# Two rounding steps of a quantised tail: from VectorE to ScalarE

## The chip, the cores and the metric

The kernel runs on one core of a Trainium2 chip. The metric is the time of one execution in device microseconds (us). The engines of the core are TensorE (PE in the profile; PEld is its weight load), VectorE (DVE), ScalarE (ACT), GpSimd (POOL) and SyncE (SP). Each works off its own queue in order, and they wait for each other by semaphores.

## The reference, cut to what matters

Four layers are computed one after the other, each x = x + ffn(cond(x)). x has the shape (4, 512, 512): 2048 tokens of 512 channels. The change touches the last stretch, in which layers L2 and L3 are done token tile by token tile. Their feed-forward parts are:

```python
def _act_quant(x):                                   # L2, one scale for each token
    scale = 127.0 / jnp.clip(jnp.max(jnp.abs(x), axis=-1, keepdims=True), EPS, None)
    return jnp.clip(jnp.round(x * scale), -128.0, 127.0) / scale
def _bitlinear(x, w, b):                             # _weight_quant: -1, 0, 1 times one mean
    return jnp.einsum('bsd,hd->bsh', _act_quant(x), _weight_quant(w)) + b
h = jax.nn.gelu(_bitlinear(x, w1, b1), approximate=False)      # 512 -> 2048
L2 = _bitlinear(h, w2, b2)                                     # 2048 -> 512
...
gate = _mx_linear(x, w_gate)                         # L3: blocks of 32 share a power of two
up = _mx_linear(x, w_up)                             # 512 -> 2048
L3 = _mx_linear(jax.nn.silu(gate) * up, w_down)      # 2048 -> 512
```

The input z of each layer's feed-forward part is sigmoid(x) times a ratio that is known beforehand (`ratios`). Rounding to an integer is done by adding and taking away MAGIC = 1.5 x 2^23 in float32.

## The kernel before, in words

The part before the tail (layers L0 and L1, and the quantised weights of L2 and L3) is not touched. The tail starts when all of it is added up (`s_x` at `ALLX`). It works on sixteen tiles of 128 tokens in a software pipeline of five stages, which `passes` writes out: pass t runs stage A for tile t+1, B for tile t, C for t-1, D for t-2 and E for t-3. Passes -1 to 2 and 13 to 18 are written out, those from 3 to 12 run in a loop of two passes each. In a pass, each engine has a queue whose order `body` fixes by hand.

- **A** takes z of L2 (`z2T`, GpSimd and ScalarE), turns it on TensorE into bank `bz_t`, and rounds it to whole numbers `qz`. This is `quantise_z` on VectorE: the largest magnitude (L610), the scale (L611 to L613), z times scale plus MAGIC into `tq` (L614), and minus MAGIC, at most 127, into `qz` (L616). TensorE turns `qz` (`s_t3`), ScalarE copies it to `qzT` (L757).
- **B** multiplies `qzT` by w1 in four chunks of 512 hidden channels (L827, banks `bh`). VectorE scales a chunk and adds the bias (L628), ScalarE takes its Gelu (L739), VectorE its largest magnitude (L620). In VectorE's queue `quantise_z` of the next tile stands between the third and the fourth chunk. With the scale of the whole row (L636 to L639), ScalarE multiplies `hh` by it and adds MAGIC, in two halves of 1024 (L754), and VectorE takes MAGIC away, at most 127, into `qh` (L669). TensorE turns `qh`, ScalarE copies it to `qhT` (L764), and TensorE multiplies it by w2 (L883). VectorE adds that to x (L699).
- **C** takes z of L3 and rounds it to a small float format (`z3`, `bz`, `mzi`, `mz8`, `mzb`; VectorE L651 to L664, GpSimd L788 and L792), turned and copied to `mzT` (L760).
- **D** multiplies `mzT` by the gate and up weights, four chunks each (L857 into the one bank `bg`, L861 into the one bank `bu`). ScalarE takes Silu of the gate chunk (L750), VectorE multiplies it by the up chunk (L646, "the `it` product"), then the product is rounded (L673 to L696, GpSimd L795 and L799).
- **E** turns the rounded product, ScalarE copies it to `ibT` (L743), TensorE multiplies it by w_down (L849), VectorE adds that to x (L660).

The order of the queues around the change, in a pass with all stages:

- VectorE: four rounds of L628 and L620 with `quantise_z` ahead of the fourth L628; the row's scale; then for k = 0 to 3 the `it` product, and behind it, for k = 0, stage C's L651 to L657 and stage E's L660; for k = 0 and 1 a half of `qh`; for k = 2 stage C's L664; for k = 1 and 3 a maximum over blocks (L673). Then the rounding of D, and L699.
- ScalarE: Sigmoid work of stages A and C; the switch of the function table to Gelu (L734); four Gelus, with `ibT` copies behind the first and third; the switch to Silu (L745); for k = 0 to 3 Silu (L750), and behind the first two a half of L754; then `qzT`, `mzT`, two halves of `qhT`; the switch to Sigmoid (L766).
- TensorE: the turns of A, the four chunks of B with E's turns between them, w_down, the eight groups of D (each `gT` group waits for the Silu before it, each `uT` group for the `it` product before it, since there is one bank each), the turns of `qz`, `mzb` and `qh`, and w2. The turn of `qh` waits until `qzT` and `mzT` are copied out of the banks that it writes.

Each engine that writes a value and reads it itself waits for its own semaphore between (`own` on VectorE).

Of the kernel before, what the change touches and what calls it, by code (L numbers as in the profile page):

```python
# [22 lines left out]
P = 128  # L23
# [37 lines left out]
def adaln_ffn_kernel(nc, A, out):  # L61
# [242 lines left out]
    ibT = sb("ibT", [P, F // P, P], BF16)  # L304
    bz = [sb(f"bz{u}", [P, D // BLOCK], F32) for u in range(4)]
    bi = [sb(f"bi{u}", [P, F // BLOCK], F32) for u in range(4)]
    magic = sb("magic", [P, 1], F32)
    warm = sb("warm", [P, 3], F32)
    xcol = sb("xcol", [P, C, P], F32)
    assert place[0] <= aux and aux + C * F * 2 + F * 4 <= 229368, (place[0], aux)  # L310
# [7 lines left out]
    def bf(b):  # L318
        return b[:, :].bitcast(BF16)
# [206 lines left out]
    HH = F // 2  # L526
    HT = HH // P
    ALLX = 4 * (NOUT + 4)
    CA, CB, CC = 4, 3, 3

    def passes(engine, body):

# [55 lines left out]

    def tail_dve(v):
        v.wait_ge(s_x, ALLX)  # L590
        v.memset(magic[:, :], MAGIC).then_inc(s_mg, 1)

        def body(t, slot, stages):
            a, i, c, d, e = t + 1, t, t - 1, t - 2, t - 3
# [12 lines left out]
            def quantise_z():  # L607

                v.wait_ge(s_t1, a + 1)
                own_a(v.tensor_reduce(sa[:, 0:1], bz_t[:, :], AX.X, ALU.max, apply_absolute_value=True))  # L610
                own_a(v.tensor_scalar(sa[:, 1:2], sa[:, 0:1], 1e-5, 1.0 / 127.0, ALU.max, ALU.mult))  # L611
                v.tensor_scalar(sa[:, 4:5], sa[:, 1:2], wmean[:, 0:1], None, ALU.mult)
                own_a(v.reciprocal(sa[:, 2:3], sa[:, 1:2]))  # L613
                own_a(v.tensor_scalar(tq[:, :], bz_t[:, :], sa[:, 2:3], MAGIC, ALU.mult, ALU.add))  # L614
                at_least(v, s_t3, a)
                v.tensor_scalar(qz[:, :], tq[:, :], MAGIC, 127.0, ALU.subtract, ALU.min).then_inc(s_qz, 1)  # L616

            def gelu_max(k):
                v.wait_ge(s_ge, HC * i + k + 1)
# [4 lines left out]
            if "B" in stages:  # L624
                for k in range(HC):
                    v.wait_ge(s_hp, HC * i + k + 1)
                    hk = hh[:, k * D:(k + 1) * D]
                    v.scalar_tensor_tensor(hk, bh[k % 2][:, :], sb2[:, 4:5], b1b[:, k * D:(k + 1) * D], ALU.mult, ALU.add).then_inc(s_hv, 1)  # L628
                    if k:
                        gelu_max(k - 1)  # L630
                    if k == 2 and "A" in stages:
                        quantise_z()

                gelu_max(HC - 1)
                v.wait_ge(s_hm, HC * i + HC)
                own_b(v.tensor_reduce(stB[:, 5:6], stB[:, 8:8 + HC], AX.X, ALU.max))  # L636
                own_b(v.tensor_scalar(stB[:, 5:6], stB[:, 5:6], 1e-5, 1.0 / 127.0, ALU.max, ALU.mult))
                v.reciprocal(stB[:, 12:13], stB[:, 5:6]).then_inc(s_hs, 1)
                own_b(v.tensor_scalar(stB[:, 7:8], stB[:, 5:6], wmean[:, 1:2], None, ALU.mult))  # L639
            for k in range(HC):  # L640
                if "D" in stages:
                    if k == 0:
                        at_least(v, s_i8, 2 * d)
                    v.wait_ge(s_sl3, HC * d + k + 1)
                    v.wait_ge(s_up, HC * d + k + 1)
                    v.tensor_tensor(it[:, k * D:(k + 1) * D], sl[k % 2][:, :], bu[:, :], ALU.mult).then_inc(s_gv, 1)  # L646
                if "C" in stages and k == 0:
                    v.wait_ge(s_sg3, c + 1)
                    v.wait_ge(s_t5, c + 1)
                    at_least(v, s_mzi, c)  # L650
                    v.tensor_tensor(z3[:, :], sgk[:, :], bx[:, :], ALU.mult).then_inc(s_z3, 1)  # L651
                    v.wait_ge(s_z3, c + 1)
                    own_c(v.tensor_reduce(bz[0][:, :], blk(z3[:, :]), AX.X, ALU.max, apply_absolute_value=True))
                    own_c(v.tensor_scalar(bz[1][:, :].bitcast(U32), bz[0][:, :].bitcast(U32), EXPONENT, None, ALU.bitwise_and))
                    at_least(v, s_mz, c)
                    own_c(v.tensor_scalar(bz[2][:, :], bz[1][:, :], TINY, 16.0, ALU.max, ALU.mult))
                    v.reciprocal(bz[3][:, :], bz[2][:, :]).then_inc(s_bz, 1)  # L657
                if "E" in stages and k == 0:
                    v.wait_ge(s_op3, e + 1)
                    v.tensor_tensor(tile_x(e), chan(bo), tile_x(e), ALU.add).then_inc(s_yo, 1)  # L660
                if "C" in stages and k == 2:
                    v.wait_ge(s_mzi, c + 1)
                    alone(v, s_passed["dve"])
                    v.tensor_scalar(mz8[:, :], mzi[:, :], 7.5 / 64, -7.5 / 64, ALU.min, ALU.max, saturate=False).then_inc(s_mz8, 1)  # L664
                if "B" in stages and k < 2:
                    part = slice(k * HH, (k + 1) * HH)
                    v.wait_ge(s_ht, 2 * i + k + 1)
                    at_least(v, s_t4, 2 * i)
                    v.tensor_scalar(qh[:, part], hh[:, part], MAGIC, 127.0, ALU.subtract, ALU.min).then_inc(s_qh, 1)  # L669
                if "D" in stages and k % 2:  # L670
                    part, blocks = slice(k // 2 * HH, (k // 2 + 1) * HH), slice(k // 2 * NI // 2, (k // 2 + 1) * NI // 2)
                    v.wait_ge(s_gv, HC * d + k + 1)
                    v.tensor_reduce(bi[0][:, blocks], blk(it[:, part]), AX.X, ALU.max, apply_absolute_value=True).then_inc(s_m3, 1)  # L673
# [29 lines left out]
    def tail_act(act):  # L703
# [14 lines left out]
        def body(t, slot, stages):  # L718
# [16 lines left out]
            for k in range(HC):  # L735
                if "B" in stages:
                    act.wait_ge(s_hv, HC * i + k + 1)
                    hk = hh[:, k * D:(k + 1) * D]
                    act.activation(hk, hk, ACT.Gelu).then_inc(s_ge, 1)  # L739
                if "E" in stages and k in (0, 2):  # L740
                    u = k // 2
                    act.wait_ge(s_t8, 2 * e + u + 1)
                    act.activation(ibT[:, u * HT:(u + 1) * HT, :].rearrange("p c t -> p (c t)"), bf(bq), ACT.Copy).then_inc(s_e8, 1)  # L743
            if "D" in stages:
                act.activation(warm[:, 1:2], magic[:, 0:1], ACT.Silu)  # L745
            for k in range(HC):
                if "D" in stages:
                    act.wait_ge(s_gp, HC * d + k + 1)
                    at_least(act, s_gv, HC * d + k - 1)
                    act.activation(sl[k % 2][:, :], bg[:, :], ACT.Silu).then_inc(s_sl3, 1)  # L750
                if "B" in stages and k < 2:
                    part = slice(k * HH, (k + 1) * HH)
                    act.wait_ge(s_hs, i + 1)
                    act.activation(hh[:, part], hh[:, part], ACT.Identity, bias=magic[:, 0:1], scale=stB[:, 12:13]).then_inc(s_ht, 1)  # L754
            if "A" in stages:
                act.wait_ge(s_t3, a + 1)
                act.activation(qzT[:, :, :].rearrange("p c t -> p (c t)"), bf(bq)[:, 0:D], ACT.Copy).then_inc(s_e3, 1)  # L757
# [1558 lines left out]
```

## Time and profile before

| | us |
|---|---|
| median of three runs | 2369.31 |
| lowest, highest | 2369.01, 2370.84 |
| the profiled execution, its own time | 2372.49 |
| its span, first to last instruction | 2370.8 |
| mean granted TensorE clock in it (1 is full) | 0.887 |

The rows of the next section come from that one profiled execution. Times of day in them are microseconds from its span's start. A row of a timeline reads: start, duration, engine, line, operation, output and inputs, how many merged, and in brackets the idle time of the engine before it and what ended it. The granted clock is 1.00 at 2.4 GHz and 0.50 at 1.2 GHz; means between them are mixtures.

### The profile page before, as it was taken

The page shows a single profiled execution, that of the slowest core. Times are in us where ns is not written, and L with a number is a line of the kernel's source. Part 1 is how long each engine was busy: PE and PEld are TensorE (multiplying, and loading weights), DVE is VectorE, ACT ScalarE, POOL GpSimd, SP SyncE. Part 2 cuts the span into 40 slices and gives each one's busy share as a digit, 9 for nine tenths or more (in the row PEclk, how much of TensorE's full clock was granted, in tenths as well). Part 3 has the DMA queues.
Part 4 walks back from the last instruction along what each step waited for, and adds up shares of the span by engine and source line. Part 5 has one row for each costly group of instructions (what it writes and reads, how often), then busy time and mean ns, then how long its engine had stood idle before and what let it go on. Part 6 is the DMA issues. An engine that isn't in the chain of part 4 may idle for free.

```text
span 2370.8 us, 26535 instructions
## 1 busy us (share of the span) xinstructions
PE 1811.0 (76%) x7548; PEld 1186.7 (50%) x7588; DVE 1697.2 (72%) x2863; ACT 1108.3 (47%) x1730; POOL 627.2 (26%) x447
## 2 busy tenths in 40 slices
PE   2112998656899999996978899988876477777775
PEld 1112877545544444443857677776665233333332
DVE  6897885555789999895654457666665388888874
ACT  7786212100477777774412152434212366666652
POOL 0111221445344444453421010010000122222221
PEclk6555999877999999998989899999997699999987
DMA  5643211012698877765310112222423400000000
GB/s 176 214 144 96 67 58 51 8 21 50 189 261 245 226 185 209 206 155 174 120 52 1 43 56 83 73 80 71 114 69 80 112 28 27 27 27 27 18 9 14
DMA packets 211964, 229.10 MB, mean 97 GB/s; under 512 B 64351, under 2 KB 139758, under 8 KB 211712
## 3 DMA queue, kind: packets, MB, share of 16 engines
q1 hardware_dynamic: 191824, 193.89, 26.4%
q0 software_dynamic: 20016, 33.73, 7.2%
q8 instruction: 56, 0.92, 0.2%
q14 instruction: 68, 0.56, 0.1%
HBM read 250.82 MB, written 73.73 MB: 137 GB/s over the span
## 4 chain that ended last, share of the span: by engine, by line
PE 34%; DVE 29%; DMA 13%; ACT 10%; issue 10%; SPq 3%; POOL 1%; ACTq 0%; DVEq 0%; POOLq 0%
PE bank L2193 9%; PE bank L2087 4%; PE bank L2208 4%; PE bank L2101 3%; DMA wq_up<-wo 3%; DMA wt<-in_L_ffn_w_dram 2%; PE bank L883 2%; PE bank L861 2%; DMA zg<-zrow,slot_token 1%; DVE wv L1308 1%; PE bank L808 1%; DVE wo L1314 1%; DVE nf L1169 1%; DVE am L1304 1%; PE bank L2189 1%
## 5 line engine op out<-in xcount | busy, mean ns | idle before, releaser
L2193 PE MATMUL bank<-ring_all,zTs 128*128 x640 | 289.8, 595 | 5.3 <-issue 4.0
L1991 POOL DMA_INDIRECT acc<-oe,slot_token x80 | 140.1, 1752 | 233.4 <-ACT oe L1771 225.7
L2193 PEld LDWEIGHTS bank<-ring_all,zTs 128*128 128x128 f32 x640 | 115.4, 190 | 124.9 <-issue 124.9
L2208 PE MATMUL bank<-ring_all,hTs 128*128 x320 | 150.8, 594 | 0.8 <-DVE hTs L1472 0.8
L2266 PE MATMUL bank<-W0h,Zh 128*128 128x512 f32 x256 | 106.2, 415 | 22.5 <-DVE cwb L1557 12.9
L2266 PE MATMUL bank<-W1h,Zh 128*128 128x512 f32 x256 | 104.3, 407 | 24.8 <-DVE cwb L1557 16.7
L2044 PE MATMUL bank<-ident,sg 128*128 128x128 f32 x64 | 17.7, 432 | 118.4 <-DVE sg L1248 118.4
L2266 PE MATMUL bank<-W0h,Zl 128*128 128x512 f32 x256 | 104.3, 407 | 0.0
L2266 PE MATMUL bank<-W0l,Zh 128*128 128x512 f32 x256 | 104.3, 407 | 0.0
L2266 PE MATMUL bank<-W1h,Zl 128*128 128x512 f32 x256 | 102.6, 401 | 0.0
L2266 PE MATMUL bank<-W1l,Zh 128*128 128x512 f32 x256 | 102.5, 400 | 0.0
L1289 DVE TENSOR_TENSOR XT<-XT,bank 128x512 f32<-128x512 f32 x96 | 62.3, 682 | 55.3 <-PE bank L2101 55.2
L861 PE MATMUL bank<-uT,mzT 128*128 128x512 bf16 x249 | 74.1, 419 | 34.2 <-DVE it L646 33.4
L1984 POOL DMA_INDIRECT zg<-zrow,slot_token x80 | 90.8, 1135 | 32.5 <-issue 22.6
L1915 POOL TENSOR_TENSOR W0l<-raw,W0h 128x1024 fp32r<-128x1024 f32 x18 | 45.0, 2502 | 201.7 <-ACT W0h L1626 193.0
L2087 PE MATMUL bank<-Zh,W1h 128*128 128x512 f32 x192 | 78.8, 410 | 18.7 <-DVE sg L1283 13.9
L1915 POOL TENSOR_TENSOR W1l<-raw,W1h 128x1024 fp32r<-128x1024 f32 x17 | 41.3, 2431 | 190.1 <-ACT W1h L1626 190.1
L1713 ACT ACTIVATE sg<-bank 128x512 f32<-128x512 f32 x48 | 28.3, 589 | 125.1 <-PE bank L2087 124.7
L646 DVE TENSOR_TENSOR it<-sl,bank 128x512 f32<-128x512 f32 x64 | 43.6, 682 | 58.8 <-PE bank L861 51.5
L2087 PE MATMUL bank<-Zh,W0h 128*128 128x512 f32 x192 | 77.4, 403 | 10.7 <-DVE sg L1283 5.3
L1717 ACT ACTIVATE G1h<-sg 128x512 fp32r<-128x512 f32 x24 | 15.2, 631 | 149.8 <-DVE sg L1283 149.8
L857 PE MATMUL bank<-gT,mzT 128*128 128x512 bf16 x256 | 74.6, 419 | 8.5 <-ACT sl L750 8.5
(403 smaller groups left out, 5272.0 us busy)
## 6 DMA issues: line engine op xcount, KB each, us to landing
ring_all<-in_L_ffn_we_dram SPq DMA_DIRECT2D x240, 512.0 KB
wt<-in_L_ffn_w_dram SPq DMA_DIRECT2D x64, 256.0 KB, 3.7
ratios<-ro SPq DMA_DIRECT2D x48, 256.0 KB, 2.5
acc<-zero SPq DMA_DIRECT2D x2, 4096.0 KB, 18.6
back<-acc SPq DMA_DIRECT2D x32, 256.0 KB
r<-ratios SPq DMA_DIRECT2D x32, 256.0 KB, 3.1
raw<-in_L_ffn_ws_dram SPq DMA_DIRECT2D x24, 256.0 KB, 3.5
ek<-fek SPq DMA_DIRECT2D x18, 256.0 KB, 3.3
```

The lines of the kernel that those rows point to most:

```text
L857: mm = pe.matmul(bg[:, :], mzT[:, q, :], gT[:, q, k * D:(k + 1) * D], start=(q == 0), stop=(q == C - 1))
L861: mm = pe.matmul(bu[:, :], mzT[:, q, :], uT[:, q, k * D:(k + 1) * D], start=(q == 0), stop=(q == C - 1))
L883: mm = pe.matmul(bo[:, :], qhT[:, q, :], w2T[:, q, :], start=(q == 0), stop=(q == F // P - 1))
L1289: v.tensor_tensor(xt, xt, obk[d][:, :], ALU.add).then_inc(s_x, 1)
L1915: g.tensor_tensor(W[par][1][:, rows:rows + 2, :], raw[q % 2][:, :, :], W[par][0][:, rows:rows + 2, :].bitcast(F32), ALU.subtract).then_inc ...
L1984: g.indirect_dma_start(out=zg[t % NG][:, :], out_offset=None, in_=zrow, in_offset=bass.IndirectOffsetOnAxis(ap=slot_token[:, t:t + 1], axi ...
L1991: g.indirect_dma_start(out=accs[t % 2], out_offset=bass.IndirectOffsetOnAxis(ap=slot_token[:, t:t + 1], axis=0), in_=oe[t % 3][:, :], in_o ...
L2087: last = pe.matmul(hbk[m][k][:, :], W[par][w][:, c, k * HU + m * P:k * HU + (m + 1) * P], Z[act][:, c, tt * S:(tt + 1) * S], start=(c == 0 ...
L2101: mm = pe.matmul(obk[d][:, :], W[par][w][:, 4 + m, d * P:(d + 1) * P], G[g_par][act][:, m, :], start=(m == 0 and (w, act) == PASSES[0]), s ...
L2193: mm = pe.matmul(hbk[1][t % 2][:, :], zTs[t % 2][:, c, :], weights(c), start=(c == 0), stop=(c == C - 1))
L2208: mm = pe.matmul(obk[1 + t % 2][:, :], hTs[t % 2][:, m, :], weights(C + m), start=(m == 0), stop=(m == 1))
L2266: mm = pe.matmul(quad[i % 4][:, :], Z[act][:, c, ti * P:(ti + 1) * P], W[par][w][:, c, :], start=(c == 0 and (w, act) == PASSES[0]), stop= ...
```

## The change

`tq` and `qz`, and the second half-step of `qh`, are issued on ScalarE. `tq` is now Identity(scale x z + MAGIC), behind the last Gelu and ahead of the switch to Silu; ScalarE waits for its own `tq` and takes MAGIC away into `qz`. `qh` is Identity(hh - MAGIC) in two halves, behind the third and the fourth Silu. The minimum with 127 is left out in both. `magic` gets a second column that holds -MAGIC. VectorE keeps the maxima and the scales; its own-engine count in stage A falls from four to three, and it waits for `s_qz` and `s_qh` where it writes the scale or the row anew.

```diff
     def tail_dve(v):
         v.wait_ge(s_x, ALLX)
-        v.memset(magic[:, :], MAGIC).then_inc(s_mg, 1)
+        v.memset(magic[:, 1:2], -MAGIC)
+        v.memset(magic[:, 0:1], MAGIC).then_inc(s_mg, 1)
...
             def quantise_z():
                 v.wait_ge(s_t1, a + 1)
+                at_least(v, s_qz, a - 1)
...
-                own_a(v.tensor_scalar(tq[:, :], bz_t[:, :], sa[:, 2:3], MAGIC, ALU.mult, ALU.add))
-                at_least(v, s_t3, a)
-                v.tensor_scalar(qz[:, :], tq[:, :], MAGIC, 127.0, ALU.subtract, ALU.min).then_inc(s_qz, 1)
...
                     v.wait_ge(s_hp, HC * i + k + 1)
+                    if k == 0:
+                        at_least(v, s_qh, 2 * i)
...
-                if "B" in stages and k < 2:
-                    part = slice(k * HH, (k + 1) * HH)
-                    v.wait_ge(s_ht, 2 * i + k + 1)
-                    at_least(v, s_t4, 2 * i)
-                    v.tensor_scalar(qh[:, part], hh[:, part], MAGIC, 127.0, ALU.subtract, ALU.min).then_inc(s_qh, 1)
...
     # tail_act, behind the four Gelus
+            if "A" in stages:
+                act.wait_ge(s_ca, CA * a + 3)
+                act.activation(tq[:, :], bz_t[:, :], ACT.Identity, bias=magic[:, 0:1], scale=stA[1 - slot][:, 2:3]).then_inc(s_mg, 1)
+                act.wait_ge(s_mg, a + 2)
+                at_least(act, s_t3, a)
+                act.activation(qz[:, :], tq[:, :], ACT.Identity, bias=magic[:, 1:2]).then_inc(s_qz, 1)
             if "D" in stages:
                 act.activation(warm[:, 1:2], magic[:, 0:1], ACT.Silu)
...
     # in the loop over k, behind Silu and the first half-step of qh
+                if "B" in stages and k >= 2:
+                    part = slice((k - 2) * HH, (k - 1) * HH)
+                    act.wait_ge(s_ht, 2 * i + k - 1)
+                    at_least(act, s_t4, 2 * i)
+                    act.activation(qh[:, part], hh[:, part], ACT.Identity, bias=magic[:, 1:2]).then_inc(s_qh, 1)
```

## Rows read from the trace of the kernel before

**Rows 1.** The page: busy time, share and count of each engine.
```profile
PE 1811.0 (76%) x7548; PEld 1186.7 (50%) x7588; DVE 1697.2 (72%) x2863; ACT 1108.3 (47%) x1730; POOL 627.2 (26%) x447
```

**Rows 2.** Windows, one per pass: length, busy time by engine, then granted clock.
```profile
2072.18:2103.42 31.24, 25.15 (x130) 11.84 (x132) 24.30 (x41) 19.03 (x29) 7.97 (x6) 0.89 0.09 25
2103.42:2132.09 28.67, 22.37 (x129) 10.90 (x132) 24.38 (x41) 19.02 (x29) 8.18 (x6) 1.00 0.10 28
2132.09:2161.75 29.66, 23.47 (x130) 11.40 (x132) 24.35 (x41) 18.91 (x29) 8.17 (x6) 0.94 0.09 26
...
sum 354.87, PE 279.28 PEld 134.86 DVE 292.19 ACT 223.85 POOL 96.00; mean PE 23.27 PEld 11.24 DVE 24.35 ACT 18.65 POOL 8.00
```

**Rows 3.** The chain of waits in the clean pass: start, us, what.
```profile
2107.43 0.76 DVE tq L614
...
2115.19 1.27 DVE qh L669
...
2122.13 1.03 ACT qhT L764
```

**Rows 4.** Timeline of VectorE in the same pass.
```profile
2107.43 0.75 DVE L614 TENSOR_SCALAR tq<-bank,stA 128x512 f32<-128x512 f32 x1
2108.22 0.43 DVE L616 TENSOR_SCALAR qz<-tq 128x512 bf16<-128x512 f32 x1
2108.57 0.74 DVE L628 SCALAR_TENSOR_TENSOR hh<-bank,stA,b1b 128x512 f32<-128x512 f32 x1
...
2116.39 0.67 DVE L646 TENSOR_TENSOR it<-sl,bank 128x512 f32<-128x512 f32 x1
2116.99 0.68 DVE L669 TENSOR_SCALAR qh<-hh 128x1024 bf16<-128x1024 f32 x1
...
2118.72 0.67 DVE L646 TENSOR_TENSOR it<-sl,bank 128x512 f32<-128x512 f32 x1
```

**Rows 5.** Timeline of ScalarE in the same pass.
```profile
2109.34 0.63 ACT L739 ACTIVATE hh<-hh 128x512 f32<-128x512 f32 x1 [2.25 <-DVE hh L628]
2109.99 1.28 ACT L745 ACT_TABLE_LOAD   x1
...
2111.39 0.58 ACT L750 ACTIVATE sl<-bank 128x512 f32<-128x512 f32 x1
2111.87 1.23 ACT L754 ACTIVATE hh<-hh,magic,stB 128x1024 f32<-128x1024 f32 x1
...
2119.06 0.60 ACT L750 ACTIVATE sl<-bank 128x512 f32<-128x512 f32 x1 [3.63 <-PE bank L857]
2120.74 0.60 ACT L757 ACTIVATE qzT<-bank 128x512 bf16<-128x512 bf16 x1 [1.09 <-PE bank L808]
```

**Rows 6.** Timeline of TensorE in the same pass: third and last `uT` group.
```profile
2117.12 1.04 PE L861 MATMUL bank<-uT,mzT 128*128 128x512 bf16 x4 [2.33 <-DVE it L646]
...
2119.45 1.04 PE L861 MATMUL bank<-uT,mzT 128*128 128x512 bf16 x3 [0.43 <-DVE it L646]
```

**Rows 7.** ScalarE's groups by line and shape, 1890 to 2371: total us, mean ns.
```profile
L754 ACT ACTIVATE hh<-hh,magic,stB 128x1024 f32<-128x1024 f32 x28 | 34.4, 1230 | 0.0
...
L764 ACT ACTIVATE qhT<-bank 128x1024 bf16<-128x1024 bf16 x28 | 27.1, 1021 | 2.7 <-PE bank L808 2.4
...
L715 ACT ACTIVATE xcol<-XT,b2c 128x128 f32 x40 | 12.6, 386 | 0.0
```

**Rows 8.** Timeline of VectorE: a wait for its own result.
```profile
2125.01 2.15 DVE L691 TENSOR_SCALAR i<-it 128x1024 fp8e4<-128x1024 f32 x1 [0.17 <-DVE it L683]
```

**Rows 9.** Timeline of TensorE in the next pass: its third `uT` group.
```profile
2145.70 1.53 PE L861 MATMUL bank<-uT,mzT 128*128 128x512 bf16 x4 [2.25 <-DVE it L646]
```

**Rows 10.** Timeline of ScalarE in that pass: last Silu and `qzT`.
```profile
2148.97 0.60 ACT L750 ACTIVATE sl<-bank 128x512 f32<-128x512 f32 x1 [4.89 <-PE bank L857]
2150.41 0.60 ACT L757 ACTIVATE qzT<-bank 128x512 bf16<-128x512 bf16 x1 [0.84 <-PE bank L808]
```

**Rows 11.** Timeline of VectorE in pass 2: the second `it` product.
```profile
1910.07 0.69 DVE L646 TENSOR_TENSOR it<-sl,bank 128x512 f32<-128x512 f32 x1 [0.41 <-PE bank L861]
```

More of the change, by code:

```diff
@@ L306, in adaln_ffn_kernel @@
     bi = [sb(f"bi{u}", [P, F // BLOCK], F32) for u in range(4)]
-    magic = sb("magic", [P, 1], F32)
+    magic = sb("magic", [P, 2], F32)
     warm = sb("warm", [P, 3], F32)
@@ L528, in adaln_ffn_kernel @@
     ALLX = 4 * (NOUT + 4)
-    CA, CB, CC = 4, 3, 3
+    CA, CB, CC = 3, 3, 3
     def passes(engine, body):
```

## The prediction

> **What bounds the kernel now.** The page comes first: TensorE is busy 76% of the span, VectorE 72%, ScalarE 47% [rows 1]. These are means over stages with different limits. The edit lies in the tail alone, so I cut the tail by pass: stretches from one Gelu table switch to the next, twelve of which (t = 3 to 14) hold all five stages. Four take 28.66 to 28.67 us at full granted clock, six take 29.49 to 29.72 at 0.94, and two take 31.16 and 31.24 at 0.89; one row of each kind stands [rows 2]. Of a clean pass TensorE works 22.4 us, VectorE 24.4, ScalarE 19.0: none fills it, so the order of waits decides.
>
> The chain of waits then shows what is. In a clean pass it runs through VectorE's rounding of z (tq), later through its rounding of the inner row (qh), and leaves the pass through ScalarE's copies of the transposes (qzT, qhT) and the second matmul of L2 [rows 3]. Both removed pieces are links of it. The timeline of VectorE [rows 4] shows no idle time in front of the second and third `it` products: it works off qh before them. ScalarE [rows 5] waits 2.25 us for the fourth hidden chunk (L628) and 3.63 us for TensorE in front of its last Silu: two holes, into which the change puts its new work. TensorE stands 2.33 us for the second `it` product [rows 6].
>
> **Price of the four instructions on ScalarE.** None stands in the trace, so I take neighbours [rows 5, 7]. 1024 against 512 columns of such a copy (L764, L757): 1.02 less 0.60 is 0.42 us for 512, or 0.82 ns a column. L754 has the form of the new tq (bias and scale per row) at 1024: 1.23; less 0.42 gives 0.81 us. Bounds: 0.60, a plain 512, and 1.23, twice the columns. L715 has the form of qz and qh (bias only), 128 columns in 0.386: plus 384 and 896 columns of 0.82 ns, 0.70 and 1.12 us. Bounds 0.60 to 0.81, and 1.02 to 1.23. The new qz also waits for its own engine's tq, which no row of ScalarE shows. On VectorE such a wait costs from 0.04 us (L614's 0.75 from 2107.43 ends at 2108.18, L616 waits for it and starts at 2108.22 [rows 4]) to 0.17 [rows 8]; I take 0.10.
>
> In sum ScalarE gets 0.81 + 0.70 + 2 x 1.12 = 3.75 us a pass, and VectorE loses 0.75 + 0.43 + 1.27 + 0.68 = 3.13 [rows 3, 4]. The work gets 0.62 us dearer: over twelve passes 7.4 us more, if ScalarE set the pass (rival 5). The Trainium skill, "ScalarE: Activation LUTs", section "Rules for kernel authors", speaks against the change: adds, minima and multiplies belong on VectorE, which it puts at up to about three times ScalarE's rate for bf16. The rows here show 1.02 to 1.23 us against 0.68 for 1024 columns (f32 in), so they agree in the direction and not in the size. Yet what is laid into a hole costs nothing, and where the holes lie is worked out now.
>
> **Part 1, z.** Without tq and qz, the fourth hidden chunk starts at 2107.43 in place of 2108.57, 1.14 us earlier [rows 4], and the last Gelu at 2108.20 in place of 2109.34 [rows 5]. Behind it the queue now holds tq and qz, then the switch to Silu. An instruction can start 0.10 us before the last ends (L754 after L750, 0.48 us for 0.58). So tq runs 2108.73 to 2109.54, qz 2109.64 to 2110.34, and the switch starts at 2110.36 where it started at 2109.99: Silu, and the first `it` product that waits for it, come **0.37 us later**. With the lower bounds this is 0, with the upper about 1.0. The bank that tq reads is next written behind the transposes of qz, far later, so that costs nothing.
>
> **Part 2, the inner row.** VectorE now goes from L660 straight to the second `it` product: it loses the 1.20 us from 2115.19 [rows 3] to 2116.39, of which 0.37 goes to part 1. So that product starts at 2115.56, and TensorE's third `uT` group at 2116.29 in place of 2117.12 (0.83 gained). The second half of qh lay between this product and the next (0.60 us from its start to its successor's): the third `it` is 1.43 us earlier, and so is the last `uT` group, 2118.02. ScalarE's last Silu waits for the last `gT` group, which follows the third `uT` group at once, so it gains 0.83: 2118.23. The first half of qh lies in the 3.63 us hole ahead of it: 1.12 us, hidden; with no hole it would delay that Silu by as much. The second half stands behind it: 2118.72 to 2119.84, so qzT comes at 2119.74, in place of 2120.74. **That is 1.00 us**, not 1.43, since this qh half now delays qzT. mzT, the qh transposes and qhT are chained behind qzT, and TensorE's second matmul behind qhT; ScalarE's table switch to Sigmoid falls into its next wait. A clean pass thus gains 1.00 us, 0.3 to 1.4 with the bounds.
>
> In passes with a lowered clock the last `gT` and `uT` groups take up to twice as long. The pass from 2132.09 has TensorE at it from 2145.70 [rows 9]. There Silu came at 2148.97 and qzT at 2150.41 [rows 10]. Silu gains the same 0.83, 2148.14; qh and the overlaps behind it take the same 1.51, so qzT comes at 2149.65: 0.76 us.
>
> Pass t = 2 works at half clock already before: its second `it` product waits 0.41 us for TensorE, not for qh [rows 11]; there the removal gives nothing and the 0.37 less some slack, about 0.3 us, is lost. Pass 1 (no Silu stage) should gain the 1.14 of part 1, rounded to 1.1, and pass 15 (no z stage) about 1.1 of the 1.20. Passes -1 and 0 lie under the loading of the weights, passes 16 to 18 hold none of the moved work: nothing.
>
> Sum: 4 x 1.00 + 8 x 0.76 + 1.1 + 1.1 - 0.3 = 12.0 us.
>
> **The clock.** All eight lowered passes have a fall at or shortly behind the stand of 2.3 us in front of the third `uT` group, as the one from 2132.09 has at 2145.70; the clean pass has the same stand [rows 6, 9], so the stand is not the whole condition. After the change it is 2.33 less 1.20, or 1.13 us. The twelve passes take 354.9 us, twelve clean ones would take 344.0: the ten falls (six passes with one, two with two) cost 10.8, or 1.1 each. I expect about half of the eight at this place to go: 4 us. Bounds: all ten go, or four more come, 4.4.
>
> **Forecast.** 12.0 + 4 = 16.0 us. The profiled execution took 2372.49 (span 2370.8 and 1.7 around it), 3.2 above the median; one like it would show 2356.5. Against the median: 2369.3 - 16.0 = **2353.3**.
>
> **The rivals.**
> 1. The clock no longer falls at all: 12 x 1.00 + 1.9 + 10.8 = 24.7, **2345**. For it: half the stand goes. Against: two falls lie elsewhere, and the idle time is partly moved to the wait for qhT.
> 2. ScalarE's new work is dear, at its upper bounds: 0.3 us a clean pass, nothing in the others, 1.2 + 1.9: 3.1 gained, **2366**; half-way to them 2361. For it: seven waits join ScalarE's queue in the loop. Against: most stand behind an instruction that is still running.
> 3. Slower: a second fall per pass. Part 1 lengthens TensorE's wait for the first Silu by 0.37 us, and a fall there would be a further one. A pass with two falls costs 31.2 - 28.7 = 2.5 us; twelve of them 30.4, 19.6 more than the falls of now, against 12.0 gained: **2377**. It decides from the eighth such pass on, if the others keep one fall. For it: two passes show it already. Against: ten don't, and the longest stand is halved. With fewer of them the gain is just given back, within 0.2%.
> 4. The place between the last Gelu and the Silu switch costs more than I think: the additions under the Gelu tables need a switch of their own, 1.28 us [rows 5], or the wait of qz for tq costs as much. Then 0.28 is lost in a clean pass, 0.52 in the others, 0.2 and 1.6 in passes 1 and 2: 1.1 + 4.2 + 1.8 less the 1.1 of pass 15 is 6.0, **2375**. Against it: the same function runs at L715 and L754 under two other sets, with no load of its own. "ScalarE: Activation LUTs" in the Trainium skill, section "Table sets: the hidden batching unit", states that identity is in every set; no run here shows it under Gelu.
> 5. ScalarE becomes the bound, each dearer instruction on the path: 7.4 slower, **2377**. The rule of the skill quoted above points this way. Against: ScalarE would work 19.0 + 3.75 = 22.8 of a pass of 27.7 us [rows 2].
>
> **Chances.** Forecast 0.55 (2346 to 2362 by itself), rival 1 0.17, rival 2 0.12, rival 3 0.10 (half of it in the milder form), rival 4 0.04, rival 5 0.02. A difference under 0.2% (4.7 us) can hardly be told from none here. Faster by more than that: forecast, rival 1 and two thirds of rival 2, 0.80. Slower: the worse half of rival 3, rivals 4 and 5, 0.11. Within: the rest, 0.09. The range 2343 to 2366 holds the forecast with its bounds, most of rival 1 and rival 2, about 8 in 10.
>
> **What would show it.** Part 1: in a clean pass, the last Gelu 1.1 us nearer to the first, tq and qz behind it at 0.81 and 0.70, the Silu switch 0.4 later. Part 2: the second `it` product straight behind L660, the stand of TensorE there near 1.1, qh on ScalarE at 1.12, qzT now waiting for ScalarE itself. Clean passes near 27.7 us, and fewer than eight falls. I am wrong if tq and qz take over 2.5 us together, if a fourth table load shows, or if falls move to the first half of the gate groups.

## The result, and the profile after

The changed kernel takes **2340.45 us** (median of four runs, 2334.73 to 2343.82) against 2369.16 for the kernel before beside it (2368.16 to 2370.84): a ratio of 0.9872, 95% interval 0.9853 to 0.9892, or 28.7 us less. I forecast 2353, in a range of 2343 to 2366. The direction was right; the gain is nearly twice the forecast, and the time lies below the range.

**The page** shows the work that moved: against [rows 1], VectorE has 63 instructions and 43 us less, ScalarE 64 instructions and 52 us more. The work became dearer, as forecast, and the kernel became faster.

```profile
PE 1788.5 (77%) x7588; PEld 1176.5 (50%) x7588; DVE 1653.8 (71%) x2800; ACT 1160.2 (50%) x1794; POOL 624.1 (27%) x447
```

**Windows, one per pass**, cut as in [rows 2], from one Gelu table switch to the next; then the whole rest from pass 15 to the end. Columns: length, busy time of TensorE, its weight loads, VectorE, ScalarE and GpSimd, then the granted clock, the DMA share and GB/s.

```profile
2026.33:2054.04 27.71, 22.25 (x132) 10.98 (x132) 21.63 (x37) 22.26 (x34) 8.18 (x6) 1.00 0.10 28
...
2109.42:2138.29 28.87, 23.92 (x132) 11.38 (x132) 21.63 (x37) 22.37 (x33) 8.16 (x6) 0.94 0.10 27
...
2248.19:2333.00 84.81, 52.49 (x264) 23.43 (x264) 45.41 (x66) 34.48 (x47) 18.75 (x10) 0.86 0.04 13
```

A clean pass, one without a fall of the clock, takes 27.7 us where it took 28.67 [rows 2]. Eleven of the twelve are now clean (the last two of them take 27.3), and one has a fall. The twelve passes (t = 3 to 14) take 332.64 us, 22.23 less than the sum in [rows 2]. From pass 15 to the end it is 84.81 us against 90.11 before, 5.30 less. Pass 1 is 1.82 shorter (23.90 for 25.72) and pass 2 is 0.16 longer (28.01 for 27.85). Together the tail from pass 1 on gains 29.2 us, close to the 28.7 between the medians. The two spans differ by more, 37.8 us (2333.0 against 2370.8), because this execution also reached pass 1 8.6 us earlier, in code that the change does not touch. That start lay between 1853.6 and 1872.2 us in the profiles of this study, and differed among copies of one kernel too; so the passes, and not the spans, are compared below.

**The chain of waits** through the clean pass from 2026.33 no longer runs through VectorE for the moved steps. They are still links of it, now on ScalarE (start, us, what):

```profile
2031.75 0.77 ACT tq L742
...
2032.55 0.06 ACT qz L745
...
2038.49 0.69 DVE it L647
...
2041.66 1.14 ACT qh L761
...
2042.80 0.50 ACT qzT L764
...
2044.07 1.03 ACT qhT L771
```

**ScalarE's timeline** in the same pass: the moved work lies behind the last Gelu, and around the last Silu.

```profile
2031.22 0.63 ACT L735 ACTIVATE hh<-hh 128x512 f32<-128x512 f32 x1 [1.21 <-DVE hh L629]
2031.75 0.76 ACT L742 ACTIVATE tq<-bank,magic,stA 128x512 f32<-128x512 f32 x1
2032.55 0.72 ACT L745 ACTIVATE qz<-tq,magic 128x512 bf16<-128x512 f32 x1
2033.29 1.28 ACT L747 ACT_TABLE_LOAD   x1
...
2038.62 1.14 ACT L761 ACTIVATE qh<-hh,magic 128x1024 bf16<-128x1024 f32 x1
...
2041.16 0.60 ACT L752 ACTIVATE sl<-bank 128x512 f32<-128x512 f32 x1 [1.40 <-PE bank L864]
2041.66 1.14 ACT L761 ACTIVATE qh<-hh,magic 128x1024 bf16<-128x1024 f32 x1
2042.70 0.59 ACT L764 ACTIVATE qzT<-bank 128x512 bf16<-128x512 bf16 x1
```

The hole in front of the last Silu has shrunk from 3.63 us [rows 5] to 1.40: the first qh half lies in it, and the Silu itself comes earlier. qzT now follows qh with no idle time.

**TensorE's timeline** there: the stand of 2.33 us in front of the third `uT` group [rows 6] is 1.14.

```profile
2039.23 1.04 PE L868 MATMUL bank<-uT,mzT 128*128 128x512 bf16 x4 [1.14 <-DVE it L647]
```

**Where the clock fell, before and after.** Of the ten falls in the twelve passes before, eight came at or shortly behind that stand; two came some 2 to 6 us into the pass, behind the stand in which TensorE waits for ibT. I call these the late and the early place. Windows of 1 us show one of each, TensorE alone (length, busy time and count, granted clock, DMA share, GB/s): first the late fall in the pass of [rows 9], before the change, whose stand ended at 2145.70.

```profile
2145.00:2146.00 1.00, 0.30 (x2) 1.00 0.81 223
2146.00:2147.00 1.00, 1.00 (x4) 0.55 0.88 246
2147.00:2148.00 1.00, 1.00 (x4) 0.50 0.19 56
2148.00:2149.00 1.00, 1.00 (x4) 0.50 0.00 0
2149.00:2150.00 1.00, 1.00 (x5) 0.74 0.00 0
```

Then the early one in the pass from 2109.42, after the change; TensorE stood until 2111.11.

```profile
2110.00:2111.00 1.00, 0.00 (x0) 1.00 0.59 175
2111.00:2112.00 1.00, 0.89 (x10) 0.87 0.00 0
2112.00:2113.00 1.00, 1.00 (x4) 0.50 0.00 0
2113.00:2114.00 1.00, 1.00 (x4) 0.50 0.00 0
2114.00:2115.00 1.00, 1.00 (x4) 0.50 0.00 0
2115.00:2116.00 1.00, 1.00 (x6) 0.92 0.00 0
```

TensorE stands at full clock, starts again, and works for some 3 us at half of it. After the change the only fall of the twelve passes is at the early place. The late place has none.

### The profile page after: what moved, and what is told of

Its sections match the earlier page's. It is cut to its first block, busy times and chain, and to the rows that moved or that the text cites. A ratio compares the mean times of both kernels' runs of the same rounds, so it can differ in the third digit from the quotient of the medians.

```text
span 2333.0 us, 26601 instructions
## 1 busy us (share of the span) xinstructions
PE 1788.5 (77%) x7588; PEld 1176.5 (50%) x7588; DVE 1653.8 (71%) x2800; ACT 1160.2 (50%) x1794; POOL 624.1 (27%) x447
## 4 chain that ended last, share of the span: by engine, by line
PE 34%; DVE 28%; DMA 12%; ACT 11%; issue 10%; SPq 2%; POOL 1%; ACTq 0%; DVEq 0%; POOLq 0%
PE bank L2200 10%; PE bank L2094 4%; PE bank L2215 4%; PE bank L2108 3%; DMA wq_up<-wo 3%; DMA wt<-in_L_ffn_w_dram 2%; PE bank L890 2%; DMA zg<-zrow,slot_token 2%; PE bank L2196 1%; DVE wv L1315 1%; DVE wo L1321 1%; DVE am L1311 1%; PE bank L868 1%; DVE nf L1176 1%; PE bank L2126 1%
## 5 line engine op out<-in xcount | busy, mean ns | idle before, releaser
L2051 PE MATMUL bank<-ident,nat 128*128 128x128 f32 x128 | 31.4, 419 | 64.2 <-DMA nat<-in_x_dram 45.6
L868 PE MATMUL bank<-uT,mzT 128*128 128x512 bf16 x256 | 67.0, 385 | 16.6 <-DVE it L647 16.6
```

The source lines that it names most:

```text
L868: mm = pe.matmul(bu[:, :], mzT[:, q, :], uT[:, q, k * D:(k + 1) * D], start=(q == 0), stop=(q == C - 1))
L2051: mm = pe.transpose(dst[:, q * P:(q + 1) * P], src(q), ident[:, :])
```

## The experiments

All times are medians, and each ratio is to the kernel before in the same rounds. The first two rows belong together. The experiments ran in three sets on three chips: in e1 to e4 the kernel before took 2365.27 us, in e5 to e7 2359.43, in e8 to e10 2359.09; across sets only the ratios can be compared. Falls are those of the profiled execution, one for each row. The changed kernel was profiled three times (after, e4_after, e9_after) and the order of e6_hole twice, with the same counts each time; the kernel before was profiled once. "Tail" is from the start of pass 1 to the end.

| kernel | clean pass | falls early | falls late | twelve passes | tail | time | ratio, 95% interval |
|---|---|---|---|---|---|---|---|
| before | 28.67 | 2 | 8 | 354.87 | 498.6 | 2369.16 | 1 |
| after | 27.70 | 1 | 0 | 332.64 | 469.4 | 2340.45 | 0.9872 [0.9853, 0.9892] |
| e1_z_only | none | 6 | 12 | 367.79 | 510.7 | 2375.65 | 1.0038 [1.0023, 1.0053] |
| e2_qh_only | 27.30 | 1 | 0 | 328.54 | 468.0 | 2333.56 | 0.9860 [0.9835, 0.9885] |
| e3_fill | 28.67 | 4 | 0 | 349.54 | 494.0 | 2361.51 | 0.9987 [0.9973, 1.0002] |
| e4_after | 27.70 | 1 | 0 | 332.66 | 469.8 | 2337.71 | 0.9876 [0.9849, 0.9902] |
| e5_standin | 29.06 | 3 | 9 | 361.62 | 506.2 | 2360.78 | 1.0004 [0.9985, 1.0023] |
| e6_hole | 27.19 | 1 | 0 | 327.03 | 465.3 | 2324.80 | 0.9848 [0.9810, 0.9886] |
| e7_later | 27.44 | 2 | 0 | 332.32 | 473.5 | 2331.11 | 0.9867 [0.9829, 0.9905] |
| e8_split | 27.28 to 27.43 | 1 | 0 | 329.61 | 467.5 | 2326.48 | 0.9853 [0.9837, 0.9870] |
| e9_after | 27.69 | 1 | 0 | 332.64 | 470.0 | 2330.94 | 0.9880 [0.9863, 0.9896] |
| e10_hole | 27.19 | 1 | 0 | 327.03 | 465.3 | 2323.42 | 0.9846 [0.9830, 0.9862] |

**e1_z_only: z alone on ScalarE.** The changed kernel with the qh halves given back to VectorE, in their old place behind the first and second `it` product.

```diff
 # tail_act
-                if "B" in stages and k >= 2:
...
-                    act.activation(qh[:, part], hh[:, part], ACT.Identity, bias=magic[:, 1:2]).then_inc(s_qh, 1)
 # tail_dve
+                if "B" in stages and k < 2:
...
+                    v.tensor_scalar(qh[:, part], hh[:, part], MAGIC, 127.0, ALU.subtract, ALU.min).then_inc(s_qh, 1)
```

> Only the z part is moved (tq and qz on ScalarE); qh stays on VectorE. Order-of-waits theory: the Silu switch comes about 0.3 us later in each of 13 passes with a Silu stage and nothing is won, so clean passes near 29.0 us. Theory S on the clock (falls follow TensorE's long stand of 2.3 us in front of the third uT group): the stand is unchanged, so about ten falls in twelve passes as before, total 2372 to 2375 against 2369. Rival P (falls depend only on how the pass length meets the clock's own rhythm): the pass length changes by 1%, so the number of falls may come out anywhere, and with few falls the total is 2362 to 2365. Rival L (VectorE's load is what counts): 1.2 us of VectorE per pass taken away wins 10 us or more, 2359 or less.

Measured: 10.4 us slower than before. Five of the six passes with one fall take 30.11 to 30.14 us (before: some 29.67), so the z part costs about 0.46 us a pass, near the 0.37 of the prediction; between clean passes (e2_qh_only and the change, below) it is 0.40. That rules out the expectation's rival L: VectorE has 1.2 us less to do in each pass, and the kernel is slower. The falls, which I had expected to stay at about ten, rose to eighteen: every one of the twelve passes now falls at the late place, and half of them at the early place too. A pass with one fall and then one with two, each cut at 10 us (TensorE alone):

```profile
2039.48:2049.48 10.00, 7.62 (x40) 1.00 0.09 26
2049.48:2069.62 20.14, 15.65 (x91) 0.92 0.10 26
2069.62:2079.62 10.00, 8.26 (x36) 0.83 0.09 26
2079.62:2100.86 21.24, 16.89 (x96) 0.92 0.09 25
```

The stand in front of the third `uT` group is what it was before, 2.33 us, in the timeline of TensorE:

```profile
2053.57 1.04 PE L866 MATMUL bank<-uT,mzT 128*128 128x512 bf16 x4 [2.33 <-DVE it L645]
2054.44 1.69 PE L862 MATMUL bank<-gT,mzT 128*128 128x512 bf16 x4
```

The group behind it takes 1.69 us where four such matmuls take 1.04 at full clock: the fall lies right there. So moving z does not help by itself here, and it harms a little.

**e2_qh_only: qh alone on ScalarE.** The kernel before with the qh halves moved as in the change, and tq and qz left on VectorE.

```diff
 # before.py, tail_dve
-                if "B" in stages and k < 2:
...
-                    v.tensor_scalar(qh[:, part], hh[:, part], MAGIC, 127.0, ALU.subtract, ALU.min).then_inc(s_qh, 1)
 # tail_act
+                if "B" in stages and k >= 2:
...
+                    act.activation(qh[:, part], hh[:, part], ACT.Identity, bias=magic[:, 1:2]).then_inc(s_qh, 1)
```

> Only the inner row's second half-step is moved (qh on ScalarE); tq and qz stay on VectorE. Order-of-waits theory: the 0.3 us of the z part are not paid, so clean passes near 27.3 us, 0.3 to 0.4 shorter than in the changed kernel, and the total 3 to 5 us under that of the changed kernel in the same rounds. Theory S: the stand is about 1.1 us, so at most two falls in the twelve passes. Rival P: another pass length, so the falls may be back, up to one a pass, and the total 5 us or more above the changed kernel.

Measured: a clean pass of 27.30 us, 1.37 less than before, no late fall, and 4.2 us less in total than the changed kernel in the same rounds (2333.56 against 2337.71; their intervals against before overlap). In the passes it is plain: 27.30 against 27.70. The two parts add up, 1.37 won by qh less about 0.4 lost by z, as the sum of the prediction had it (1.37 less 0.37). A whole pass in windows:

```profile
2001.37:2028.67 27.30, 21.98 (x130) 1.00 0.10 29
```

**e3_fill: the stand filled, nothing moved.** The kernel before, and in TensorE's queue eight additional matmuls of 128x512 between the third gT group and its uT group, into a hidden-row bank that is free then. Their result is not used.

```diff
                     mm.then_inc(s_gp, 1)
+                    if "B" in stages and k == 2:
+                        pe.wait_ge(s_hv, HC * i + HC)
+                        for q in range(8):
+                            pe.matmul(bh[0][:, :], mzT[:, q % C, :], gT[:, q % C, 0:D], start=(q % C == 0), stop=(q % C == C - 1))
```

> The kernel before, with eight extra matmuls of 512 columns in TensorE's queue between the third gT and the third uT group of stage D, in passes that have stage B too; their result goes to a bank of stage B that is read already, and is used by nothing. They take about 1.7 us at full clock and lie in the stand of 2.3 us. Theory S: the falls at this place go, two or fewer are left of ten in the twelve passes, which take 344 to 348 us in place of 355, and the total is 2358 to 2363. Rival P: a clean pass stays at 28.67 us, so the falls stay at about ten; the total is 2369 or more, since extra matmuls at half clock delay the uT group by up to 1 us.

Measured: the late falls go from eight to none, with the order of the pass as it was (clean pass 28.67). In the timeline of TensorE the additional matmuls (L862) stand in the gap, and what is left of the stand is 0.61 us:

```profile
2044.65 1.89 PE L862 MATMUL bank<-gT,mzT 128*128 128x512 bf16 x8
...
2047.14 1.04 PE L865 MATMUL bank<-uT,mzT 128*128 128x512 bf16 x3 [0.61 <-DVE it L646]
```

The pass is as long as before, so rival P, by which the length of the pass alone sets the number of falls, is out. What I had not expected are four early falls in place of two, at 1.4 to 1.5 us each (30.07 to 30.16 for 28.67). They take back about half: the falls of the twelve passes cost 5.5 us in place of 10.8. The ratio is 0.9987, which its interval does not tell from 1, so what the late falls are worth shows in the passes here, and not in the total. A pass without and one with such a fall, the latter cut at 10 us:

```profile
2033.44:2062.11 28.67, 24.09 (x137) 1.00 0.10 28
2062.11:2072.11 10.00, 8.26 (x36) 0.83 0.09 26
2072.11:2092.26 20.15, 17.40 (x104) 1.00 0.09 26
```

**e4_after: the changed kernel once more.** No edit; the question was whether its single fall was luck.

> The changed kernel once more, in the rounds of the others, to read off its spread and how many falls of the clock its twelve passes hold in a second profile. Theory S: one or two falls again, clean passes 27.7 us, tail 29 us shorter than before. Rival V (the single fall and the 2333 us of the first profile were luck): five or more falls, tail 20 to 25 us shorter.

Measured: the same picture, one early fall, none late, twelve passes of 332.66 us; and again in **e9_after** (332.64), the changed kernel beside the last two versions:

> The changed kernel in the rounds of the two better orders: clean passes 27.7 us, at most one fall in the twelve passes and that behind the ibT wait, total 9 to 13 us over the kernel with tq and qz in the hole. By the rival that the small number of falls was luck, five or more.

**e5_standin: the change, and VectorE as busy as before.** VectorE gets an additional instruction of the size of a qh half at each of the two old places. It reads the bias row and writes a scratch row that nobody reads.

```diff
+    scr = sb("scr", [P, F], BF16)
...
+                if "B" in stages and k < 2:
+                    part = slice(k * HH, (k + 1) * HH)
+                    v.tensor_scalar(scr[:, part], b1b[:, part], MAGIC, 127.0, ALU.subtract, ALU.min)
```

> The changed kernel, and at the two old places of qh VectorE does a stand-in again: the same operation on 1024 columns of the bias row into a scratch row that nothing reads. ScalarE's queue is that of the changed kernel. Theory S: the second it product is again about 1.2 us late and TensorE's stand in front of the third uT group again 2.3 us, so falls of the clock come back at this place in eight or more of the twelve passes; a pass without fall 28.6 to 28.8 us, with one 29.6 to 30.2, total 20 to 25 us over the changed kernel. Rival E (the falls went because ScalarE does the work, or because TensorE's other waits moved): no fall at this place, total 12 us over the changed kernel, from the 1.0 us per pass alone.

Measured: the whole gain is gone (1.0004, interval 0.9985 to 1.0023). By the ratios that is about 30 us over the changed kernel, more than the 20 to 25 that I had expected. A pass without a fall takes 29.06 us, 1.36 more than after and also more than expected, and nine of twelve passes have a late fall again. The timeline of VectorE shows the stand-in ahead of the second `it` product, and that of TensorE, one pass later, the old stand:

```profile
2009.80 1.20 DVE L669 TENSOR_SCALAR scr<-b1b 128x1024 bf16<-128x1024 f32 x1
2010.92 0.67 DVE L648 TENSOR_TENSOR it<-sl,bank 128x512 f32<-128x512 f32 x1
```

```profile
2041.80 1.04 PE L872 MATMUL bank<-uT,mzT 128*128 128x512 bf16 x4 [2.33 <-DVE it L648]
2042.67 1.57 PE L868 MATMUL bank<-gT,mzT 128*128 128x512 bf16 x4
```

So what counts is not that ScalarE does the rounding, but that VectorE no longer does half a row of it ahead of the second `it` product. e3_fill took the late falls away by filling the stand alone, and this run brought them back by restoring it.

**e7_later: the same on VectorE, nothing on ScalarE.** The kernel before with only the place of the qh halves changed: behind the third and fourth `it` products instead of the first and second.

```diff
-                if "B" in stages and k < 2:
-                    part = slice(k * HH, (k + 1) * HH)
-                    v.wait_ge(s_ht, 2 * i + k + 1)
+                if "B" in stages and k >= 2:
+                    part = slice((k - 2) * HH, (k - 1) * HH)
+                    v.wait_ge(s_ht, 2 * i + k - 1)
```

> The kernel before with one edit: VectorE does the two halves of qh behind the third and fourth it products instead of the first and second; nothing is moved to ScalarE. Theory O (only the place in VectorE's order mattered, not the engine): the second it product is as early as with qh on ScalarE, clean passes 27.3 to 27.6 us, at most two falls at the place in front of the third uT group, total 29 to 34 us under before. Rival W (VectorE's work is what counts): the 1.9 us stay on VectorE's way and come back behind the fourth it product, passes 28.3 us or more, total at most 10 us under before.

Measured: a clean pass of 27.44 us, no late fall, and a ratio of 0.9867: the gain of the whole change with not one instruction moved to another engine, and with the minimum of 127 kept. In the timeline of VectorE qh now stands behind the third and the fourth `it`:

```profile
2009.12 0.68 DVE L646 TENSOR_TENSOR it<-sl,bank 128x512 f32<-128x512 f32 x1
...
2011.94 0.69 DVE L669 TENSOR_SCALAR qh<-hh 128x1024 bf16<-128x1024 f32 x1
...
2013.50 0.69 DVE L669 TENSOR_SCALAR qh<-hh 128x1024 bf16<-128x1024 f32 x1
```

Both halves take 0.69 us here. In the old place the first half took 1.27 [rows 3] and the second 0.68 [rows 4], so some 0.6 us of what the prediction took for VectorE's price came with the place; what made it dear there was not tested.

**e6_hole: z moved into ScalarE's other hole.** The change, with tq and qz not ahead of the switch to Silu but behind the third Silu, ahead of the first qh half.

```diff
-            if "A" in stages:
+                if "A" in stages and k == 2:
                     act.wait_ge(s_ca, CA * a + 3)
                     act.activation(tq[:, :], bz_t[:, :], ACT.Identity, bias=magic[:, 0:1], scale=stA[1 - slot][:, 2:3]).then_inc(s_mg, 1)
...
                 if "B" in stages and k >= 2:
```

> The changed kernel with tq and qz moved down ScalarE's queue, from ahead of the Silu switch to behind the third Silu, ahead of the first half of qh. Order-of-waits theory: the switch follows the last Gelu at once, the first Silu then waits for the first gT group and comes 0.8 us earlier; tq, qz and the qh half (2.5 us together) fit into the hole ahead of the last Silu. Clean passes near 26.9 us against 27.7, total 9 to 11 us under the changed kernel. Rival H: the hole is too small, the last Silu is late by what was won, pass 27.3 or more and total within 4 us of the changed kernel.

Measured: 27.19 us for a clean pass, 0.5 less than after, where I had expected 0.8. The switch and the first Silu come earlier, but the first `it` product now waits for TensorE's first uT group (timeline of VectorE), which waited for Silu before the change:

```profile
1997.36 0.69 DVE L647 TENSOR_TENSOR it<-sl,bank 128x512 f32<-128x512 f32 x1 [1.54 <-PE bank L868]
```

By the medians it is the fastest version. **e10_hole** is the same kernel again, in the rounds of e9_after:

> The order with tq, qz and both halves of qh on ScalarE behind the third and fourth Silu once more, beside the changed kernel on one chip: clean passes 27.2 us (0.5 of the 0.8 us won, since the first it product waits for its uT group), total 6 to 12 us under the changed kernel; if the difference of the earlier rounds was the chip's, 0 to 3 us.

2323.42 us against 2330.94 for the change, 7.5 less, the ratios' intervals 0.9830 to 0.9862 and 0.9863 to 0.9896. e6_hole's expectation of 9 to 11 is missed, as its expected clean pass was.

**e8_split: the second qh half back to VectorE.** e6_hole, with that half on VectorE behind the fourth `it` product, since it stands in front of qzT on ScalarE.

```diff
 # tail_act
-                if "B" in stages and k >= 2:
+                if "B" in stages and k == 2:
 # tail_dve
+                if "B" in stages and k == 3:
+                    part = slice(HH, F)
...
+                    v.tensor_scalar(qh[:, part], hh[:, part], MAGIC, 127.0, ALU.subtract, ALU.min).then_inc(s_qh, 1)
```

> tq, qz and the first half of qh on ScalarE behind the third Silu, the second half of qh on VectorE behind the fourth it product: nothing of the change is left between the last Silu and qzT. Order-of-waits theory: qzT comes 0.3 us earlier than with all on ScalarE in that place; clean passes near 26.9 us against 27.2, total 3 to 4 us under that kernel. Rival: VectorE's half delays what follows the fourth it product, and the pass stays at 27.2 us or more. No fall of the clock in front of the third uT group by theory S.

Measured: passes of 27.28 and 27.43 us in turn, longer than e6_hole. The total is 3.1 us above e10_hole, but the two intervals overlap. The rival came true, and my reason for this order fell: VectorE is at work just there, and ScalarE then waits for VectorE's update of XT (timeline of ScalarE).

```profile
2019.39 0.63 ACT L733 ACTIVATE sgk<-XT 128x512 f32 x1 [0.40 <-DVE XT L700]
```

## Why the prediction was wrong in size

**The prices held.** ScalarE's groups by line and shape over the tail: total us and mean ns.

```profile
L761 ACT ACTIVATE qh<-hh,magic 128x1024 bf16<-128x1024 f32 x28 | 31.9, 1139 | 0.0
...
L742 ACT ACTIVATE tq<-bank,magic,stA 128x512 f32<-128x512 f32 x13 | 9.9, 761 | 0.0
L745 ACT ACTIVATE qz<-tq,magic 128x512 bf16<-128x512 f32 x13 | 9.4, 721 | 0.4
```

These are 1.14, 0.76 and 0.72 us against the forecast 1.12, 0.81 and 0.70. The wait of qz for tq, which no row of before showed, is 0.04 us (2031.75 + 0.76 = 2032.51 to 2032.55) against the 0.10 that I took.

**So did the steps of the order, but for one.** They are measured in a clean pass from the switch to Gelu (us):

| step | forecast | measured |
|---|---|---|
| last Gelu earlier | 1.14 | 1.03 |
| switch to Silu later | 0.37 | 0.39 |
| second `it` product earlier | 0.83 | 0.81 |
| third `it` product earlier | 1.43 | 1.26 |
| last Silu earlier | 0.83 | 0.81 |
| qzT earlier | 1.00 | 0.95 |
| stand before the third uT group | 1.13 | 1.14 |
| the pass shorter | 1.00 | 0.97 |

The third `it` product came less early than forecast: with qh gone, the maximum over blocks (L673 before, L669 after) follows the product whose result it reads, and the two products start 1.88 us apart (2038.49 and 2040.37) where 1.73 was forecast. It did not lengthen the pass, because qzT decides its end.

One reading of the prediction was incomplete. The chain before does not leave the pass through qzT, which [rows 3] do not show either. It runs from the third `it` product over VectorE's `mz` and GpSimd's `mzb` into TensorE's turns (the chain of waits before):

```profile
2119.96 1.03 POOL mzb L792
2121.03 0.40 PE bank L808 x4
```

qzT was a near second: its copy ended at 2121.34, the turn of `mzb` at 2121.43, and the turns of qh followed at 2121.49. After the change qzT is the later one by the chain shown above, and the turn of `mzb` comes 1.24 us earlier. The sum held because `mzb`, of which the prediction says nothing, moved by more than qzT.

**The step that failed is the clock term**: "I expect about half of the eight at this place to go: 4 us." All eight went. A pass with one fall took about 1.0 us longer before (29.67 against 28.67), and one with two 2.5; over the twelve passes 10.8 in all. Now there is one, at 1.17 (28.87 less 27.70). The term is thus 10.8 less 1.2, or 9.6, not 4. With it goes a part of the order term: the prediction gave the eight lowered passes 0.76 us each, and a pass that no longer falls gains the full 1.00, in sum 1.9 more. These two give 7.5 of the 8.1 us by which the twelve passes gained more than the 14.1 forecast for them (10.1 of order, 4 of clock).

**A second error of the same kind**: pass 15 was costed at 1.1, with no clock in it. From pass 15 on the changed kernel is 5.30 shorter, 4.34 of it in that pass alone: from its mark to the last Sigmoid work of the tail (`sgk`) TensorE's windows are, before and after,

```profile
2280.66:2309.87 29.21, 21.07 (x106) 0.88 0.03 10
2248.19:2273.06 24.87, 18.47 (x108) 1.00 0.04 11
```

In it the clock fell twice before, 2 and 16 us from the mark, and after the change not until 27 us from it. I had counted falls in the twelve whole passes only. How the 3.2 us beyond the 1.1 divide between the two falls and the order of this pass was not measured by itself. Passes 1 and 2 gave 1.8 and -0.2 against 1.1 and -0.3. In sum 29.2 is 16.0 plus 8.1, 4.2, 0.7 and 0.1 (the rounded differences).

The argument behind the failed step was: the clean pass has the same stand of 2.33 us, "so the stand is not the whole condition". That is true and was still a poor ground for taking half. In three kernels with a stand of 2.25 to 2.40 us there the late falls were 8, 12 and 9 of 12 passes (before, e1_z_only, e5_standin); with 1.28, 1.14 or 0.61 us they were none in any kernel (nine profiles of six kernels). With the stand this long a fall is likely, not certain; with the stand halved or filled there was none.

**The rivals.** Rival 1, with no falls in the twelve passes, came nearest in its mechanism: 2345. It missed the falls of pass 15, and one early fall is left. Rival 2 (dear instructions) is out by the prices. Rival 3, more falls per pass, did not occur here, but e1_z_only shows that it was no idle thought: with z moved and qh left, six passes of twelve have two falls and the kernel is 10.4 us slower than before. The second falls came at the early place, though, not at the wait for the first Silu that the rival names. The 0.39 us that part 1 adds to TensorE's wait for the first Silu did cost; what prevented the rest was part 2. Rival 4 is out: ScalarE loads three tables a pass as before, and the additions under the Gelu tables need none. Rival 5 is out: ScalarE works 22.26 us of 27.7. The rule of the Trainium skill quoted there ("ScalarE: Activation LUTs", "Rules for kernel authors"), that such work belongs on VectorE, agrees with the traces on price: a half of qh takes 1.14 us on ScalarE and 0.68 or 0.69 on VectorE, 1.27 only as the first half in its old place. Taken alone it would have forecast the wrong sign: what decided was which instruction stood behind the moved one in its old queue. e7_later has the rule's engine and the change's gain.

**Open.** What decides whether a stand is followed by a fall is not settled: the passes before that did not fall have the same stand. The early falls came in one to six passes of twelve, most with the z part alone. The stand there is for ibT, 1.9 to 2.1 us in most kernels; in e7_later and e8_split it is 2.1 to 2.4 us and only two and one passes fell, so the length of the stand does not decide it alone. Why e3_fill had four of them, I can't say. Nor does any run show why the start of the tail moves by up to 19 us between profiles of the same unchanged code.

## What to carry to other kernels

Look first at what is queued behind an instruction on its engine and who waits for that, and only then at which engine executes it cheapest: leaving qh on VectorE, but behind the third and fourth `it` products, gained as much as moving it. A stand of TensorE that is long in every pass should be costed with the falls of the clock behind it, and in the first pass after the steady ones too, for they may be worth about as much as the waiting itself (9.6 us against 12 times 0.97 here). And test the parts of a change one by one: here the z part lost 0.4 us a pass inside a change that gained 29, and cost nothing in another hole (27.19 us a pass against 27.30 without it).

## What the runs showed of the hardware that I had not expected

- The clock fell behind stands of TensorE of some 2 us. Of 12 passes with a stand of 2.25 to 2.40 us before the third uT group, 8, 12 and 9 had a fall there; with 1.28 us or less, none. At the early place, with 1.9 to 2.4 us, 1 to 6. The granted clock goes from 1.00 to 0.50, that is from 2.4 to 1.2 GHz, for some 3 us of work.
- One fall costs a pass 0.8 to 1.4 us at the late place (29.49 to 29.72 less 28.67 before, 30.07 to 30.47 less 29.06 in e5_standin) and 1.2 to 1.7 at the early one (28.87 less 27.70 after, 28.98 less 27.28 in e8_split).
- Eight matmuls that nobody needs, in a stand, took away the eight falls behind it at no cost to a clean pass (28.67 and 28.67); at the early place there were then four falls in place of two.
- Half a row of the same rounding took VectorE 1.27 us in one place of its queue and 0.68 or 0.69 in others.
- ScalarE stood idle for only 0.04 us in its wait for its own result, and an Identity from the accumulator bank (tq, 0.76 us for 512 columns) costs hardly more than one from SBUF (qz, 0.72).
